# Four stacked graph networks on 128 graphs: the second network's biases as constant tiles, the z product from rounded parts, and the second attention score spread over the partitions by two transfers

### Which function is being tuned?

```python
def L0(x, adj, W1, W2, W3):                      # adj * adj is the weighting
    h = relu((adj*adj) @ (x @ W1)); h = relu((adj*adj) @ (h @ W2))
    return (adj*adj) @ (h @ W3)                  # z = h @ W3 is 128 wide
def L1(x, adj, Wg0, bg0, Wg1, bg1, ...):
    h = relu(einsum('ts,bsh->bth', adj, x @ Wg0 + bg0))
    h = relu(einsum('ts,bsh->bth', adj, h @ Wg1 + bg1))
    # then four LSTMs, over windows of 1, 2, 3 and 4 nodes, each writing h back
    ...
def L2(h, adj, W, a):
    Wh = h @ W
    s1 = Wh @ a[:128, 0]; s2 = Wh @ a[128:, 0]
    e = s1[:, :, None] + s2[:, None, :]          # every row needs the whole of s2
    e = where(e >= 0, e, 0.2 * e); e = where(adj == 0, -inf, e)
    return softmax(e) @ Wh
def L3(x, A, W1, ..., W2, ...):                  # normalised adjacency, two dense layers
    ...                                          # with batch statistics over all graphs
x = layernorm(x + L0(x)); x = layernorm(x + L1(x))
x = layernorm(x + L2(x)); x = layernorm(x + L3(x))
```

### What does the change do?

Four things change, and with them the order of the steps.

- The bias of each of the two graph layers was one more product on TensorE into the same bank. It is now worked out once in the first body as a constant tile: `floor0` (the first layer's, negated) and `shift1` (the second layer's). VectorE takes the maximum with `floor0` where ScalarE took the ReLU before, and the identity relu(a + c) = max(a, -c) + c moves the remaining c through the following product into `shift1`. For the second layer VectorE adds `shift1` in PSUM, and then ScalarE and VectorE make the parts as before.
- The product of z with the squared adjacency was one fp32 product; it is now three from rounded parts, with a high copy on ScalarE and a subtraction on VectorE.
- The second attention score was made by two products of a matrix of ones with the parts of the scaled transpose, which gave it on all partitions. VectorE now makes it as it makes the first one, one column a graph; it is stored to DRAM and loaded back onto all 128 partitions.
- `ORDER` is another one, and so the turns of the four banks.

```diff
-    ("stats2", 0), ("ax", 0), ("gates", 0), ("ax", 1), ("hout", 0), ("tanhc", 0), ("stats2", 1), ("h1", 0),
...
-    ("gah", 1), ("backT", 0), ("backT", 1), ("gx", 0), ("gx", 1),
+    ("ax", 0), ("gates", 0), ("ax", 1), ("tanhc", 0), ("h1", 0), ("hout", 0), ("gates", 1), ("tanhc", 1),
+    ("h1", 1), ("hout", 1), ("ah1", 0), ("rest", 0), ("rest", 1), ("stats2", 0), ("gates", 2), ("tanhc", 2),
...
+    ("gh", 1), ("gx", 0), ("gates", 10), ("gah", 1), ("hout", 10), ("tanhc", 10), ("agg", 1), ("stat", 0),
+    ("backT", 0), ("backT", 1), ("stat", 1), ("gx", 1),
 ]
...
-SCALAR_MOVES = {("h1", 0), ("h1", 1), ("z", 0), ("gax", 0), ("gh", 0), ("x2T", 0),
+SCALAR_MOVES = {("h1", 0), ("h1", 1), ("gax", 0), ("x2T", 0),
                 ("h2a", 1), ("h2b", 0), ("h2b", 1), ("wh", 0), ("pT", 0)}
 VECTOR_MOVES = {("h2a", 0)}
-SETUP_STEPS = 11
-MEMSETS = 6
+SETUP_STEPS = 12
+MEMSETS = 4
...
-        rs4 = sb("rs4", [128, 1, N], fp32r)
-        bg4 = sb("bg4", [128, 2, D], fp32r)
+        floor0 = sb("floor0", [128, 1, D])
+        shift1 = sb("shift1", [128, 1, N])
...
-            sp.wait_ge(setup_dve, SETUP_STEPS)
-            sp.wait_ge(setup_pool, MEMSETS)
-            for k in range(4):
-                sp.dma_start(rs4[k:k + 1, 0, :].bitcast(fp32), rs_hl[:, k // 2, :].bitcast(fp32))\
-                  .then_inc(rows_built, 16)
-                sp.dma_start(bg4[k:k + 1, :, :].bitcast(fp32), bg_hl[:, :, k % 2, :].bitcast(fp32))\
-                  .then_inc(rows_built, 16)
-
...
+                    if step == "s1":
+                        u = t - LAG[step]
+                        counts = [u * 2 + h + 1, u * 16, u * 16 + 16, (u + 1) * 2 + h + 1]
+                        if isinstance(t, int):
+                            counts[3] = min(counts[3], 2 * UNITS)
+                        else:
+                            counts = [sp.to_reg(count) for count in counts]
+                        sp.wait_ge(ready["s2"], counts[0])
+                        if not isinstance(t, int) or u > 0:
+                            sp.wait_ge(s2_spread[h], counts[1])
+                        sp.dma_start(s2_dram[h].rearrange("(n b) -> n b", b=BH), s2[:, BH * h:BH * h + BH])                          .then_inc(s2_stored[h], 16)
+                        sp.wait_ge(s2_stored[h], counts[2])
+                        sp.wait_ge(ready["xl"], counts[3])
+                        sp.dma_start(s2b[:, h].rearrange("p b n -> p (b n)"),
+                                     s2_dram[h:h + 1, :].to_broadcast([128, BH * N])).then_inc(s2_spread[h], 16)
...
+            def bias_rows():
+
+                pe.wait_ge(setup_dve, SETUP_STEPS - 2)
+                pe.wait_ge(loaded_second, 16 * len(SECOND_LOADS))
+                mm(G[0:1, 0, 2 * D:3 * D], rs_col, AT[:], start=True, stop=True)
+                mm(G[0:1, 0, 3 * D:4 * D], bg0_col, wg1_raw, start=True, stop=True).then_inc(setup_pe, 1)
+
+            def bias_tiles():
+
+                pe.wait_ge(setup_dve, SETUP_STEPS - 1)
+                mm(G[:, 1, D:2 * D], rs, bg[:, 0, :], start=True, stop=True)
+                mm(G[:, 2, D:2 * D], wgb, ars, start=True, stop=False)
+                mm(G[:, 2, D:2 * D], bg[:, 1, :], rs, start=False, stop=True).then_inc(setup_pe, 1)
...
-                    mm(per_batch(fill(step, h, t)), A2T[:], z[:, h], start=True, stop=True)\
-                        .then_inc(full(step, h), 1)
+                    o = per_batch(fill(step, h, t))
+                    for a, d in PASSES:
+                        i = mm(o, A2_parts[:, a, :], gah_parts(h)[d], start=(a == d), stop=(a, d) == PASSES[-1])
+                    i.then_inc(full(step, h), 1)
...
-                    if isinstance(t, int) and t == 0:
-                        pe.wait_ge(rows_built, 16 * 4 * 2)
-                    mm(o, rs4[:, 0, :], bg4[:, 0:1, :].to_broadcast([128, BH, D]), start=True, stop=False,
-                       skip_group_check=True)
-                    for b in range(BH):
-                        i = mm(o[:, b, :], yT[:, h, b, :], wg0[:], start=False, stop=(b == BH - 1),
-                               skip_group_check=True)
+                    for b in range(BH):
+                        i = mm(o[:, b, :], yT[:, h, b, :], wg0[:], start=True, stop=True)
...
-                    mm(o, bg4[:, 1, :], rs4[:].to_broadcast([128, BH, N]), start=True, stop=False)
                     if isinstance(t, int) and t == 0:
                         pe.wait_ge(split_lo, 3)
                     for a, d in PASSES:
-                        i = mm(o, wg1[:, a, :], gah_parts(h)[d], start=False, stop=(a, d) == PASSES[-1])
+                        i = mm(o, wg1[:, a, :], gah_parts(h)[d], start=(a == d), stop=(a, d) == PASSES[-1])
...
-                    i.then_inc(full(step, h), 1)
-                if step == "s2":
-                    o = per_batch(fill(step, h, t, needs="x2T"))
-                    for d in (HI, LO):
-                        i = mm(o, ones_r[:], u_parts(h)[d], start=(d == HI), stop=(d == LO))
...
-                if step == "x2T":
-                    act.wait_ge(setup_dve, SETUP_STEPS)
-                    if not isinstance(t, int) or t > LAG[step]:
-                        act.wait_ge(hpre_stored[h], (t - LAG[step]) * 16)
-                    act.activation(u_parts(h)[HI], per_batch(bank_of(step, h)), ACT.Copy, scale=wa2[:])\
-                        .then_inc(ready["u_hi"], 1)
...
+                if step == "z":
+                    if not isinstance(t, int) or t >= LAG["s2"]:
+                        act.wait_ge(ready["E"], half_number("s2", t, h) + 1)
+                    take(step, h, t, gah_parts(h)[HI], "z_hi")
...
-                    take(step, h, t, xl[:, HI, BH * h:BH * h + BH, :], "xl_hi", ACT.Relu)
+                    act.wait_ge(ready["gx_shifted"], n + 1)
+                    act.activation(xl[:, HI, BH * h:BH * h + BH, :], per_batch(bank_of(step, h)), ACT.Relu)\
+                        .then_inc(ready["xl_hi"], 1)
...
+            V.tensor_copy(A2_parts[:, HI, :], A2T[:]).then_inc(a2_hi, 1)
+            dve.wait_ge(a2_hi, 1)
+            V.tensor_tensor(A2_parts[:, LO, :], A2T[:], A2_parts[:, HI, :].bitcast(fp32), ALU.subtract)
...
-                if step in ("gah", "agg"):
-                    name = "gy2T" if step == "gah" else "agg"
-                    hi, lo = gah_parts(h) if step == "gah" else agg_parts(h, n)
+                if step in ("z", "gah", "agg"):
+                    name = {"z": "z", "gah": "gy2T", "agg": "agg"}[step]
+                    hi, lo = agg_parts(h, n) if step == "agg" else gah_parts(h)
...
+                if step == "gh":
+                    wait_filled(dve, step, h, t)
+                    V.tensor_tensor(h1[:, h, :, 0:D], per_batch(bank_of(step, h)),
+                                    floor0[:].to_broadcast([128, BH, D]), ALU.max).then_inc(ready["gh1"], 1)
                 if step == "gx":
+                    o = per_batch(bank_of(step, h))
+                    wait_filled(dve, step, h, t)
+                    V.tensor_tensor(o, o, shift1[:].to_broadcast([128, BH, N]), ALU.add)\
+                        .then_inc(ready["gx_shifted"], 1)
...
-                if step == "x2T":
-                    dve.wait_ge(ready["u_hi"], n + 1)
-                    V.scalar_tensor_tensor(u_parts(h)[LO], per_batch(bank_of(step, h)), wa2[:],
-                                           u_parts(h)[HI].bitcast(fp32), ALU.mult, ALU.subtract)\
-                        .then_inc(ready["u"], 1)
...
+                    if not isinstance(t, int) or t > LAG[step]:
+                        dve.wait_ge(s2_stored[h], (t - LAG[step]) * 16)
+                    dve.wait_ge(ready["s1"], n + 1)
+                    for b in range(BH):
+                        i = V.scalar_tensor_tensor(wh[:, h, b, :], x2[:, h, b, :], 1.0, wa2[:], ALU.mult, ALU.mult,
+                                                   accum_out=s2[:, BH * h + b:BH * h + b + 1])
+                    i.then_inc(ready["s2"], 1)
...
-                    o = per_batch(bank_of(step, h))
+                    dve.wait_ge(s2_spread[h], (t - LAG[step]) * 16 + 16)
+                    if not isinstance(t, int) or t > LAG[step]:
+                        dve.wait_ge(hpre_stored[h], (t - LAG[step]) * 16)
+                    o = s2b[:, h].rearrange("p b n -> p (b n)").rearrange("p (n b) -> p b n", b=BH)
...
+                        dve.wait_ge(setup_pe, 6)
+                        V.tensor_scalar(floor0[:, 0, :], G[:, 1, D:2 * D], -1.0, None, ALU.mult)
+                        chain(V.tensor_copy(shift1[:, 0, :], G[:, 2, D:2 * D]))
```

More of the change, by code:

```diff
@@ new lines @@
+    ("h1", 1), ("hout", 1), ("ah1", 0), ("rest", 0), ("rest", 1), ("stats2", 0), ("gates", 2), ("tanhc", 2),
+    ("stats2", 1), ("norm2", 0), ("hout", 2), ("h2a", 0), ("s1", 0), ("inputs", 3), ("x2T", 0), ("gates", 3),
+    ("tanhc", 3), ("norm2", 1), ("wh", 0), ("hout", 3), ("h2b", 0), ("s1", 1), ("x2T", 1), ("s2", 0), ("gates", 4),
```

(83 more changed lines are left out.)

### Where does the old version spend its time?

How to read it: one execution, slowest core, us unless ns; L and a number is a source line. 1 busy time by engine, 2 the same in 40 slices (tenths; PEclk the granted TensorE clock), 3 DMA queues, 4 the chain that set the end, 5 groups by cost and what they waited for, 6 DMA issues and landing times.

```text
span 1436.4 us, 28238 instructions
## 1 busy us (share of the span) xinstructions
PE 1380.1 (96%) x8824; PEld 1214.9 (85%) x8824; DVE 1130.6 (79%) x3539; ACT 965.6 (67%) x2013; POOL 283.4 (20%) x477
## 2 busy tenths in 40 slices
PE   7899999999999999999999999999999998867987
PEld 6798999999898989899999989898989997754465
DVE  4558787878888787878787888878787878886777
ACT  4566676666757676767666675767676765646878
POOL 0111211212121212121121212121212112200067
PEclk9999999999999999999999999999999999988999
DMA  3000010101010100001010101010000100054424
GB/s 113 16 8 8 8 38 2 44 0 44 0 44 0 37 7 29 15 7 37 0 43 0 44 0 44 0 36 8 29 15 7 37 0 29 1 206 149 160 93 154
DMA packets 29801, 54.30 MB, mean 38 GB/s; under 512 B 3386, under 2 KB 4676, under 8 KB 29636
## 3 DMA queue, kind: packets, MB, share of 16 engines
q1 hardware_dynamic: 29764, 53.84, 10.8%
HBM read 28.66 MB, written 25.17 MB: 37 GB/s over the span
## 4 chain that ended last, share of the span: by engine, by line
PE 87%; DVE 8%; ACT 2%; issue 1%; POOL 0%; SPq 0%; DMA 0%; DVEq 0%; POOLq 0%; ACTq 0%
PE G L789 31%; PE F L679 12%; PE F L690 8%; PE F L864 4%; PE F L780 3%; PE F L750 2%; PE F L773 2%; PE F L667 2%; PE F L700 2%; PE F L717 2%; PE F L694 2%; PE F L710 2%; PE F L767 2%; PE F L648 2%; DVE x L1118 2%; PE F L726 1%
## 5 line engine op out<-in xcount | busy, mean ns | idle before, releaser
L941 ACT ACTIVATE G<-G,gbias 128x512 f32<-128x512 f32 (+2 forms) x448 | 240.1, 536 | 149.5 <-PE G L789 147.2
L789 PE MATMUL G<-XW,wih 128*128 128x256 f32 (+2 forms) x1584 | 299.4, 327 | 5.7 <-DVE XW L1247 3.1
L789 PEld LDWEIGHTS G<-XW,wih 128*128 128x128 f32 x1584 | 240.5, 189 | 32.0 <-DVE XW L1247 8.5
L789 PE MATMUL G<-hs,whh 128*128 128x256 f32 (+2 forms) x1152 | 203.5, 311 | 0.3 <-DVE hs L1252 0.2
L679 PE MATMUL F<-y2T,w 128*128 128x512 f32 x768 | 190.2, 397 | 3.0 <-DVE y2T L1130 3.0
L789 PEld LDWEIGHTS G<-hs,whh 128*128 128x128 f32 x1152 | 171.8, 188 | 8.7 <-DVE hs L1252 0.4
L574 POOL TENSOR_TENSOR XW<-H,XW 128x256 fp32r<-128x256 f32 (+1 forms) x112 | 95.7, 877 | 383.3 <-ACT XW L949 383.3
L679 PEld LDWEIGHTS F<-y2T,w 128*128 128x128 f32 x768 | 140.9, 188 | 31.7 <-DVE wg L1082 2.6
L555 POOL TENSOR_TENSOR lnve<-lnmv,eps 128x4 f32<-128x4 f32 x96 | 19.1, 199 | 611.4 <-DVE lnmv L1112 611.4
L954 ACT ACTIVATE tanhc<-cell 128x512 f32<-128x512 f32 (+2 forms) x176 | 90.0, 511 | 54.7 <-DVE cell L1230 26.6
L1118 DVE TENSOR_SCALAR x<-x,lnmv,lnr 128x128 f32<-128x128 f32 x384 | 120.3, 380 | 3.7 <-POOL lnr L557 3.7
(11 more groups left out here) (181 smaller groups left out, 2803.4 us busy)
## 6 DMA issues: line engine op xcount, KB each, us to landing
xin<-in_x SPq DMA_DIRECT2D x32, 256.0 KB, 2.7
x_dram<-x SPq DMA_DIRECT2D x32, 256.0 KB, 2.0
hpre_dram<-E SPq DMA_DIRECT2D x32, 256.0 KB, 2.0
X<-hpre_dram SPq DMA_DIRECT2D x8, 1024.0 KB, 9.2
X<-x_dram SPq DMA_DIRECT2D x8, 1024.0 KB, 5.5
out_rows<-fin SPq DMA_DIRECT2D x32, 256.0 KB, 2.0
AGG<-in_l_wihT SPq DMA_DIRECT2D x1, 1024.0 KB, 7.2
AGG<-in_l_whhT SPq DMA_DIRECT2D x1, 768.0 KB, 7.8
```

Of the source, the lines that this page charges most:

```text
L789: i = mm(o, weights[:, a, g * D:(g + 1) * D], data[d], start=first and (a, d) == PASSES[0], stop=last and (a, d) == PASSES[-1], skip_group ...
L941: act.activation(gact[:, 0:width] if g == GATE_G else G[:, g, 0:width], G[:, g, 0:width], ACT.Tanh, bias=gbias[:, p - 1, g:g + 1], scale=1 ...
```

### What were the times without the change?

| | us |
|---|---|
| time, median of 3 (1443.07 to 1444.35) | 1444.24 |
| the profiled execution's own time | 1438.16 |
| its span in the trace | 1436.4 |
| TensorE matmuls busy | 1380.1 (96%) |
| TensorE weight loads busy | 1214.9 (85%) |
| VectorE busy | 1130.6 (79%) |
| ScalarE busy | 965.6 (67%) |
| GpSimd busy | 283.4 (20%) |

### Did it help?

Change in run time: +2.8%.

The changed kernel takes 1485.05 us (1482.99 to 1486.95) against 1444.30 us (1443.07 to 1444.66) for the kernel before: a ratio of 1.0283, with a 95% interval of 1.0264 to 1.0303. It is slower by about 41 us. The profiled execution has a span of 1485.1 us, 48.7 us more than that of before. Some 8 us of these 48.7 come from which executions were profiled: that of before took 1438.16 us, 6 us less than its median, and that of after 1486.92 us, 2 us more.

What follows compares the result with a forecast made beforehand. The prediction took TensorE to bound the loop: 1444.2 us less 34.9 us of TensorE work plus 6 us of waits gave about 1415 us, with a range of 1407 to 1431 us.

Steps and rivals of the forecast that it cites:

- 6 us of waits: Over the whole loop: TensorE sometimes waits for late operands as VectorE gets busier; 6 us added to the sum.
- What TensorE loses: In the loop: second score, both bias products and a cheaper z product save 1.09 us a half, 34.9 us over 32 halves.
- VectorE keeps up with its work: In the loop: VectorE gets 5 us more a unit, 68 us in about 76 us, near 90% busy; it fits.
- The strongest way to the other side: In each unit: VectorE stops keeping up, 3 us of new TensorE waits against 2.2 us saved, 1457 us; slower had chance 0.07.
- The loop taken as work only: In the loop: whatever leaves TensorE, busy 199.79 of 200 us, shortens the time directly while other engines deliver in time.
- The two transfers are small and their user stands several steps later: Second score's store and load back: claimed small, with their user several steps later; no separate time put in the sum.
- Start and tail hardly change: Before and after the loop: claimed hardly any change; no time put in the sum.

### Why was the prediction wrong?

**Main cause.** The prediction was 1415 us, from 34.9 us less on TensorE and 6 us of waits; measured were 1485.05 us, a ratio of 1.028. The change made VectorE's loop longer, 301 instructions instead of 276, and moved its start, so that its code no longer stayed loaded from one round to the next. At each of the 12 backward branches VectorE's next instruction came about 2.9 us after the branch instead of 0.3, and the engine stood idle for 2.4 us instead of not at all, just where TensorE needs its next operand; code was fetched again in every round. With the loop only shifted, by 64 small instructions ahead of it, the kernel took 1455.92 us, a ratio of 1.0098, and its span fell by 31.6 us: 27.2 in the 12 units of the loop, which hold 11 of the pauses, and 3.5 in the stretch behind, which holds the twelfth. (By the ratios, 1.0283 and 1.0098, it is about 27 us.) The kernel before, given a VectorE loop of the same length and place by idle memsets and nothing else of the change, rose to 1504.13 us, a ratio of 1.043; shifted by 64 instructions more, it took 1440.44 us in a single execution, as it does without the memsets (1440.63).

The Trainium skill, "Runtime: NRT & Kernel Launch", section "Instruction fetch mechanics", says that a taken branch whose target is outside the current window of two pages has to fetch the page first. The trace agrees with the effect: 2.77 to 3.04 us from the branch to the next instruction and five packets of 8 KB a round when it happens, 0.3 us and no packet when it does not.

**What TensorE loses: right in kind, a little off in size.** The products that were to leave were priced at 1.09 us a half of a unit, 2.2 us a unit, and by the starts of TensorE's products they left at that price. With VectorE's loop only shifted the unit is 76.6 us after 77.85: 1.2 us of the 2.2 arrive. The other 1 us, 12 us over the 12 units, goes into short pauses between products, up to 0.4 us each; the longest stand at products that wait for the LSTMs' new state (`hs`) and for low parts, both from VectorE. The prediction had put 6 us into its sum for such waits, half of that.

**VectorE keeps up with its work: right.** It was said to be near 90% busy; with its loop shifted it is at 182.87 of 200 us, 91%, and TensorE at 199.60. The strongest way to the other side was put as VectorE not keeping up with its work, with 3 us of new waits in each unit. The size is that of what happened (78.9 us a unit measured against 75.7 from the price of the products, 3.2 us), but that is luck, as its cause is not: 2.3 us of it are the pause at the branch, and the same work without the pause leaves TensorE busy.

**The loop taken as work only: the step that failed.** The prediction said that what leaves TensorE shortens the time as long as the other engines deliver in time, and it checked this by VectorE's busy time alone; every instruction was priced by its duration, and 6 us were put in for late operands. That instructions are also code, and that the loop's code has a length and a place, was no term of the sum. VectorE delivered late although it had time to spare: the 12 units took 947.0 us where the price of the products gives 908, 39 us more, of which the pauses are 27 and the short waits 12. The trace of before held a part of it: 276 instructions between two branches, a gap of 0.3 us at each, and not one instruction packet in the loop.

**"The two transfers are small and their user stands several steps later": wrong in the last body.** In the loop it holds; VectorE waits for the spread score 0.7 us a unit. In the last body no other work fills the steps between, and the 2 KB store of the score sat behind six loads of 1 MB on the same queue for 11.57 us; the body took 57.0 us instead of 39.1. With the loads issued behind the transfers the kernel took 1474.92 us and the body 46.7 us, so about 10 of its 17.9 us were these loads. The rest was not taken apart. TensorE's clock can be a part of it: in the last body the granted clock was at the 1.2 GHz level for 46 us (from 1304.2 us on, ahead of the 16.7 us that TensorE then stood idle for the score), and for 36 us with the loads moved, where the kernel before had it there for 23 us.

**"Start and tail hardly change": wrong.** Up to the second unit the kernel takes 61.3 us instead of 53.5, and from there to the fourth 2.7 us more; between the last unit's start and the last body it takes 6.9 us more, and 3.4 us more once the shift has removed the twelfth pause. In the first unit the trace names the new wait: TensorE stands 3.67 us for the low part of z, which VectorE makes only after some 5 us of rounding weights, where z waited 0.69 us for ScalarE before. Behind it the granted clock is at the 1.2 GHz level for 13.7 us, where it was at the other level before; TensorE's matmuls are busy for 11.8 of 14 us there, so by an estimate the lower clock costs up to 6 us, the most of the 7.8. For the other stretches it is argued, not shown, that the added passes of VectorE (0.69 us each) lie in chains that nothing hides; no run changed the order or the passes alone. And the start moves easily: the two variants of the kernel before with nothing but idle memsets reached the second unit after 56.4 and 56.7 us.

**What is left.** With VectorE's loop shifted and the six loads moved, both at once, the kernel takes 1445.35 us, a ratio of 1.0020 (1.0009 to 1.0030): the gain of 14.0 us in the 12 units is there (920.2 instead of 934.2 us), and start, transitions and last body take it back (63.1 instead of 53.5 us at the start, 45.3 instead of 39.1 in the last body). Even without the two faults the change would not have given the 29 us that were forecast.

### What carries over to other kernels?

Before adding instructions to a loop, count those of each engine between two backward branches, and look at the gap at the branch and at the packets on the instruction queue; if a change brings packets into the loop, shift it by some dozens of small instructions (64 did it here) and measure again before judging the change. The idle time behind such a branch can be put down to an engine that had long been done, as here to ScalarE, so compare the times. A saving per unit counts only in the units where its engine is the limit: price the first and the last body separately. And a small transfer on a path needs a look at what is issued ahead of it on the same queue, in the last body above all.

### What did the runs show of the hardware that was not expected?

- From a backward branch of VectorE to its next instruction it took 0.3 us or 2.8 to 3.1 us with the same 301 instructions, depending on where they lie; shifting them by 64 switched between the two, in both kernels. In the old order a second stop of 1.18 us followed. Which place is good was not worked out ahead; only two places were tried for this length in each kernel.
- The same pause cost 27.2 us over 12 units in the changed kernel (947.0 against 919.8 us), 2.3 us a unit, and 57.5 us in the kernel before with the same code length, 4.8 us a unit. In the second TensorE waited 3.2 us a unit instead of 1.9, and its granted clock fell to the 1.2 GHz level behind every wait (a mean of 0.97 over the loop) instead of behind 2 of 12.
- A 2 KB store took 11.57 us from issue to landing behind 6 MB of loads on its queue, and 2.2 us from its issue to the issue of the load that waits for it with the queue free.
- The addition of the spread score reads every fourth element and takes 441 ns for 128x128, where reading the same from PSUM side by side took 343 ns. Both the step and the memory differ; which of them is the reason was not tried.
